# The order of all engines remade from other charges, and convolution history by 16 more projected columns

**Profile.** The page is one execution under the profiler, slowest core; times in us unless marked ns, Lnnn a source line. Parts: engine busy times, 40 slices in busy tenths (PEclk is TensorE's granted clock), DMA queues, the critical chain, the costliest instruction groups (busy, mean ns, idle before and its releaser), DMA issues.

```text
span 2914.9 us, 53779 instructions; the slowest of 8 cores (2882.3 to 2914.9 us)
## 1 busy us (share of the span) xinstructions
PE 2041.0 (70%) x18464; PEld 1398.8 (48%) x18464; DVE 2149.9 (74%) x1811; ACT 1762.4 (60%) x3012; POOL 463.2 (16%) x870
## 2 busy tenths in 40 slices
PE   5324536455365878977978877968868679767869
PEld 3212213233242655744654644745644556546757
DVE  3478757577697687998897998897999899880020
ACT  2447745666455867667768677668688477660222
POOL 1131101121111211111111110211111111101211
PEclk8557757777676988988988998979989889879889
DMA  7786657798894896766896775877756756536556
GB/s 145 168 215 186 183 141 187 184 244 244 235 237 143 262 286 210 239 204 167 242 280 192 221 215 152 250 233 213 218 165 194 236 170 219 171 109 203 194 183 210
DMA packets 330397, 593.98 MB, mean 204 GB/s; under 512 B 57082, under 2 KB 200890, under 8 KB 330130
## 3 DMA queue, kind: packets, MB, share of 16 engines
q0 software_dynamic: 104096, 361.42, 41.7%
q1 hardware_dynamic: 226036, 229.13, 29.1%
HBM read 420.18 MB, written 70.42 MB: 168 GB/s over the span
## 4 chain that ended last, share of the span: by engine, by line
PE 39%; DMA 19%; ACT 17%; SPq 9%; issue 9%; DVE 7%; POOL 0%; ACTq 0%; DVEq 0%; POOLq 0%
PE PB L1635 16%; PE PB L1687 8%; ACT dA L1310 7%; DMA xh<-hist 3%; PE PB L1726 3%; PE FB L1504 3%; DMA d_win<-fw 2%; SPq L475 2%; DMA DXR<-DX 2%; DVE U L927 2%; DMA fxn<-d_xs 2%; DMA x<-xh 2%; ACT L1310 2%; SPq L541 2%; SPq L458 1%
## 5 line engine op out<-in xcount | busy, mean ns | idle before, releaser
L927 DVE TENSOR_TENSOR_SCAN U<-dA,U 128x3088 bf16<-128x3088 f32 (+1 forms) x192 | 1128.0, 5875 | 146.7 <-ACT dA L1310 146.4
L1310 ACT ACTIVATE dA<-DXR,cst_sb 128x384 f32<-128x384 f32 (+1 forms) x1536 | 742.2, 567 | 151.7 <-DVE U L927 65.7
L1635 PE MATMUL PB<-wp_sb,hT 128*128 128x256 bf16 x5120 | 613.2, 279 | 64.7 <-DMA hT<-d_yg 40.8
L1687 PE MATMUL PB<-xnP,wp_sb 128*128 128x384 bf16 (+1 forms) x3072 | 538.9, 323 | 61.5 <-ACT hT L1404 60.8
L1635 PEld LDWEIGHTS PB<-wp_sb,hT 128*128 128x128 bf16 x5120 | 510.0, 100 | 146.9 <-issue 76.6
L1687 PEld LDWEIGHTS PB<-xnP,wp_sb 128*128 128x128 bf16 x3072 | 311.6, 102 | 238.0 <-issue 100.6
L739 POOL DMA_DIRECT2D wp_sb<-d_wp x392 | 207.3, 529 | 1264.1 <-PE PB L1687 691.7
L911 DVE TENSOR_TENSOR U<-DXR,bcB_sb 128x3072 bf16<-128x3072 bf16 (+1 forms) x192 | 301.8, 1575 | 104.4 <-DMA DXR<-DX 94.8
L1504 PE MATMUL FB<-fxn,fw 128*128 128x384 bf16 (+1 forms) x1280 | 274.9, 370 | 76.6 <-ACT xs L1264 56.6
L943 DVE TENSOR_TENSOR U<-U,bcC_sb 128x3072 bf16<-128x3072 bf16 (+1 forms) x192 | 302.2, 1574 | 0.2
L1093 DVE TENSOR_TENSOR XR<-XR,PB 128x512 f32<-128x512 f32 x96 | 64.8, 680 | 265.1 <-PE PB L1642 264.7
(11 more groups left out here) (157 smaller groups left out, 2136.6 us busy)
## 6 DMA issues: line engine op xcount, KB each, us to landing
wp_sb<-d_wp POOLq DMA_DIRECT2D x392, 512.0 KB, 5.2
DXR<-DX SPq DMA_DIRECT2D x256, 288.0 KB, 6.2
fw<-d_win POOLq DMA_DIRECT2D x160, 256.0 KB, 4.8
wp_sb<-d_qv POOLq DMA_DIRECT2D x60, 512.0 KB, 5.5
x<-xh SPq DMA_DIRECT2D x256, 99.0 KB, 4.1
DXR<-DX SPq DMA_DIRECT2D x128, 192.0 KB, 4.5
wp_sb<-wp POOLq DMA_DIRECT2D x40, 512.0 KB, 13.2
d_wp<-wp_sb POOLq DMA_DIRECT2D x40, 512.0 KB, 11.7
```

Of the source, the lines that this page charges most:

```text
L927: ve.tensor_tensor_scan(out=u, data0=dA[:, p % 2, 0:8 * (T + 2)], data1=u, initial=0.0, op0=ALU.mult, op1=ALU.add).then_inc(*at("scan", p))
L1310: a = ac.activation(out=seg(dA, p % 2, T)[:, 4 * h + j, 2:T + 2], in_=DXR[:, p % 3, h, 0:T], func=AF.Exp, scale=Aq[:, col:col + 1])
L1635: m = te.matmul(out=PB[:, b, q2 * 256:(q2 + 1) * 256], lhsT=lhs(pc * 8 + kk, j), rhs=w[:, kk * 256:(kk + 1) * 256], start=(pc == 0 and kk ...
L1687: m = te.matmul(out=PB[:, b + i, 0:T], lhsT=w[:, i * 1024 + c * 128:i * 1024 + (c + 1) * 128], rhs=xnP[:, c, 0:T], start=(c == 0), stop=False)
```

**Starting point.**

| what | value |
|---|---|
| three runs | 3048.67, 2926.72, 3035.17 us; median 3035.17 |
| profiled execution's own time | 2916.49 us |
| its span (slowest of 8 cores; the others from 2882.3) | 2914.9 us |
| PE, DVE, ACT, POOL busy | 70%, 74%, 60%, 16% |
| mean granted TensorE clock of the eight cores | 0.826 to 0.831 |
| chain that ended last, by engine | PE 39%, DMA 19%, ACT 17%, SPq 9%, issue 9%, DVE 7% |
| of it, lines the diff touches | DMA xh<-hist 3%, PE FB L1504 3%, SPq L475 2%, DMA x<-xh 2%, SPq L458 1% |

**Computes.**

```python
x = x + mamba(layernorm(x))      # W_in 1024 -> 4096, causal convolution of 15 taps on 2048 channels,
                                 # selective scan with 16 states, gate, W_out
x = x + ffn(layernorm(x))        # 1024 -> 4096 -> 1024, GELU, plus low-rank terms from x
x = x + block_attention(layernorm(x))   # blocks of 64 tokens, 16 heads
x = x + ffn(layernorm(x))        # the same weights
...
xz = einsum('bld,ed->ble', xn, W_in) + b_in
xin, z = xz[..., :ED], xz[..., ED:]
xc = pad(xin, K - 1 on the left of time)          # K = 15
xc = silu(depthwise_conv(xc, conv_w) + conv_b)
```

**Modification.** Two things change. First, history: the normalised and transposed input `fxb` gets 16 columns in front, which VectorE copies from the end of the last chunk (`fxh`), the 16 x tiles of chunks 1 to 5 are projected over 16 + T columns, and one activation evicts all of them. The 80 transfers into `xh` and the 64 into `hist` go, with their waits. Second, order: the charges for transfers, the leads, margins, windows and the price of a table load are replaced, margins are by chunk, positions get a pace by chunk, and TensorE's steps are charged 1.08 of what they declare. The steps of the other parts of the kernel stay; their sequence on each engine changes.

```diff
-PIPE = {"wp": (1.75, 200), "wc": (3.4, 360), ..., "x4": (1.6, 50), ...
+PIPE = {"wp": (2.012, 200), "wc": (4.0, 430), ..., "x4": (1.84, 50), ...
...
-        slow = 1.0 + (90.0 if ring else 200.0) / packet
+        slow = 1.0 + pipes[3 - ring] / packet
...
+        pipes[2 + ring] = packet
-    return pipes[ring] + 2.0
+    return pipes[ring] + 2.5
...
     LEAD = {
         "SP": {
-            "S": (-170.012, -182.462, -160.622, -158.815, -145.926, -147.757),
+            "S": (-112.70822, -100.46608, -88.58846, -99.15899, -92.26711, -118.82057),
...
+    PACE = {
...
-    WINDOW = {"SP": 0.149, "POOL": 0.099, "DVE": 0.491, "ACT": 2.82, "PE": 0.197}
-    RELOAD = 0.124
+    WINDOW = {"SP": 0.0, "POOL": 3.47008, "DVE": 36.40137, "ACT": 2.10798, "PE": 0.14549}
+    RELOAD = 7.25637
...
-                lst.append(k + LEAD[e][s][k] + cum.get(k, 0.0) / max(tot[k], 1e-9))
+                lst.append(k + LEAD[e][s][k] + PACE[e][s][k] * (cum.get(k, 0.0) / max(tot[k], 1e-9)))
...
-        end = t + extra + st["dur"]
+        end = t + extra + st["dur"] * (1.08 if e == "PE" else 1.0)
...
-    fxn = sb("fxn", [128, 8, TM], BF16)
+    fxb = sb("fxn", [128, 8, 16 + TM], BF16)
-    hist = sb("hist", [128, 16, 16], BF16)
+    fxn = fxb[:, :, 16:16 + TM]
...
             def x4_load(c):
-                tails_in(c)
-                yield k, 0.4
                 sy.wait_ge(*sv("xe", k, c))
-                sy.wait_ge(*sv("tf%d" % sl, k, c))
...
-                if k < NCH - 1:
-                    sy.dma_start(out=hist[:, c, :], in_=xh[:, sl, T:T + 16]).then_inc(...)
-                yield k, 2.7
+                yield k, 2.3
...
                     sy.wait_ge(*sv("fm", k, "z", 15))
+                    if k < NCH - 1:
+                        sy.wait_ge(*sv("fxh", k))
...
-                ve.wait_ge(*sv("xe", 0, 15))
-                ve.tensor_copy(out=hist[:, :, :], in_=XH0[:, :, 256:272]).then_inc(*at("azero", 4))
+            if k < NCH - 1:
+                ve.wait_ge(*sv("fm", k, "x", 15))
+                ve.tensor_copy(out=fxb[:, :, 0:16], in_=fxb[:, :, T:T + 16]).then_inc(*at("fxh", k))
+                yield k, 0.2
...
-                ac.activation(out=xh[:, c % 2, 16:16 + T], in_=FB[:, fb_u(k, "x", c), 0:T], func=AF.Identity,
+                ac.activation(out=xh[:, c % 2, 0:16 + T], in_=FB[:, fb_u(k, "x", c), 0:16 + T], func=AF.Identity,
                               bias=bev[:, c:c + 1]).then_inc(*at("xe", k, c))
...
+                    if kind == "x":
+                        dst, src = FB[:, bank((k, kind, c)), 0:16 + T], fxb[:, :, 0:16 + T]
...
-                    m = te.matmul(out=dst, lhsT=w[:, q * 128:(q + 1) * 128], rhs=fxn[:, q, 0:T],
+                    m = te.matmul(out=dst, lhsT=w[:, q * 128:(q + 1) * 128], rhs=src[:, q, :],
```

More of the change, by code:

```diff
@@ L59, in sv @@
         return self.sems[name], (self.known.get((name,) + key, 1) if self.known is not None else 1)
[L63 to L68, removed]
+PIPE = {"wp": (2.012, 200), "wc": (4.0, 430), "wt": (2.2, 260), "xc": (1.955, 200), "fc": (1.955, 200),
+        "ws": (0.977, 200), "wsx": (0.977, 200), "cws": (1.955, 52), "fw": (0.977, 200), "cw": (0.517, 200),
+        "cc": (1.15, 150), "cs": (0.517, 150), "rp": (2.3, 115), "x4": (1.84, 50), "th": (0.115, 10),
+        "tf": (0.115, 10), "xst": (0.46, 45), "xss": (0.805, 85), "zss": (0.402, 30), "xl": (0.805, 85),
+        "zl": (0.402, 30), "xrl": (3.22, 45), "bcB": (1.61, 45), "bcC": (1.61, 45), "ys": (0.46, 45), "dg": (0.31, 30),
+        "dgs": (2.3, 30), "zs": (3.45, 10), "yt": (3.335, 45), "fx": (1.897, 200), "xr": (1.897, 200),
+        "xo": (1.897, 200)}
 def landing(gives, end, pipes, ring):
@@ L91, in plan_order @@
         "SP": {
-            "F": (60.464, 54.38, 72.42, 59.245, 78.464, 34.276),
-            "S": (-170.012, -182.462, -160.622, -158.815, -145.926, -147.757),
-            "P": (59.859, 53.641, 45.346, 16.662, 76.796, 51.16),
+            "F": (-35.10427, -29.50467, -31.94715, -49.7931, -12.14617, -55.40035),
+            "S": (-112.70822, -100.46608, -88.58846, -99.15899, -92.26711, -118.82057),
+            "P": (-61.13597, -73.91268, -38.78298, -53.19069, -35.00327, -38.89392),
         },
@@ L96, in plan_order @@
         "POOL": {
-            "F": (-59.409, -74.843, -59.852, -60.138, -79.337, -79.983),
-            "P": (-106.981, -98.201, -92.384, -91.762, -96.187, -92.123),
+            "F": (-36.09279, -59.08601, -53.61581, -60.69055, -65.05899, -68.81507),
+            "P": (-115.19896, -96.05518, -68.15591, -125.00334, -103.86724, -95.69221),
         },
         "DVE": {
-            "F": (32.243, 30.655, 53.118, 39.134, 61.239, 42.143),
-            "S": (63.285, 85.599, 67.222, 72.526, 84.04, 89.438),
@@ L103, in plan_order @@
-            "P": (19.924, 28.934, 36.098, 20.972, 28.98, 11.487),
+            "F": (-42.01745, -27.80269, -9.46332, -32.73768, -19.98238, -19.5953),
+            "S": (104.28828, 96.38748, 51.67314, 103.36194, 111.00299, 95.41334),
+            "P": (43.45887, 45.58805, 42.30135, 27.00821, 30.78933, 13.57852),
         },
         "ACT": {
-            "F": (-11.631, -15.585, -2.092, -32.026, 9.554, -13.735),
-            "S": (170.046, 158.275, 174.953, 157.738, 186.439, 175.607),
-            "P": (-33.501, -37.69, -31.42, -34.806, -33.443, -28.206),
+            "F": (39.80204, 30.28561, 58.31909, 20.16703, 38.818, 22.39757),
@@ L109, in plan_order @@
+            "S": (128.28264, 119.44247, 131.26157, 110.68311, 125.15598, 119.02467),
+            "P": (-64.83563, -69.56797, -78.08683, -110.6713, -51.3075, -83.47727),
         },
         "PE": {
-            "F": (-70.163, -80.125, -25.699, -74.919, -61.837, -76.36),
-            "S": (-93.071, -110.083, -120.66, -129.018, -109.262, -126.995),
-            "P": (-86.957, -93.354, -100.919, -101.311, -91.637, -88.38),
+            "F": (-78.44231, -46.71531, -24.50315, -65.53904, -71.21398, -49.17376),
@@ new lines, in plan_order @@
+            "S": (-140.82678, -138.26549, -178.47177, -140.93503, -136.17706, -159.58289),
+            "P": (-83.70287, -90.15078, -69.46457, -98.73676, -87.57993, -98.44919),
+        },
+    }
+    PACE = {
+        "SP": {
+            "F": (0.1, 2.41169, 4.28636, 2.21322, 2.82069, 0.96263),
+            "S": (0.73403, 0.75881, 0.55474, 0.48833, 0.34575, 1.19693),
+            "P": (0.27493, 0.24389, 1.46184, 4.02082, 1.94913, 3.72185),
+        },
+        "POOL": {
+            "F": (2.96958, 0.65402, 0.1, 2.8842, 0.53696, 0.2803),
+            "P": (0.98032, 1.58978, 0.93666, 1.25309, 2.79428, 1.36604),
+        },
+        "DVE": {
+            "F": (0.10023, 2.50352, 1.57001, 2.56676, 0.37871, 1.89409),
+            "S": (0.1, 0.1, 1.5307, 2.37115, 3.06481, 4.71666),
+            "P": (0.92331, 0.54654, 2.05163, 1.84348, 0.10934, 2.11675),
+        },
+        "ACT": {
+            "F": (0.1573, 2.664, 2.36665, 5.62601, 0.1, 1.61136),
+            "S": (3.5447, 3.18171, 0.1509, 6.14459, 0.1, 2.7156),
+            "P": (1.30403, 3.49004, 0.2562, 1.5433, 1.52774, 1.64035),
+        },
+        "PE": {
+            "F": (0.34333, 3.73691, 1.79704, 2.60695, 2.15443, 1.01586),
+            "S": (0.45616, 2.52925, 0.40755, 0.1, 1.18601, 4.53546),
+            "P": (3.7737, 2.7753, 1.17514, 0.43338, 1.71237, 0.10888),
@@ L116, in plan_order @@
     MARGIN = {
[L117 to L121, removed]
-    }
-    WINDOW = {"SP": 0.149, "POOL": 0.099, "DVE": 0.491, "ACT": 2.82, "PE": 0.197}
-    RELOAD = 0.124
+        "SP": {
+            "F": (0.0, 0.0, 0.0, 0.0, 0.0, 0.92202),
+            "S": (0.0, 0.0, 0.0, 0.51305, 0.0, 0.0),
+            "P": (1.91424, 0.96196, 0.0, 0.0, 3.2516, 0.0),
+        },
+        "POOL": {
+            "F": (0.0, 6.12056, 0.0, 0.0, 1.37823, 1.48624),
+            "P": (2.06836, 0.0, 0.0, 0.0, 3.2821, 0.0),
+        },
+        "DVE": {
+            "F": (0.0, 1.57885, 0.0, 0.0, 0.0, 0.0),
+            "S": (0.0, 0.0, 0.0, 0.0, 0.0, 0.0),
+            "P": (0.0, 0.0, 0.0, 0.0, 0.0, 0.0),
+        },
+        "ACT": {
+            "F": (0.0, 0.0, 0.0, 0.29721, 0.0, 0.0),
+            "S": (0.92604, 0.0, 0.0, 0.0, 0.0, 0.0),
+            "P": (0.0, 0.29922, 0.0, 0.0, 0.0, 0.0),
+        },
+        "PE": {
+            "F": (0.0, 0.0, 0.0, 0.0, 1.16851, 0.0),
+            "S": (0.0, 0.07525, 0.0, 0.078, 0.05776, 0.0),
+            "P": (0.0, 0.0, 0.0, 0.0, 0.0, 0.0),
+        },
+    }
+    WINDOW = {"SP": 0.0, "POOL": 3.47008, "DVE": 36.40137, "ACT": 2.10798, "PE": 0.14549}
+    RELOAD = 7.25637
     pos = {}
@@ L142, in plan_order @@
     order = {e: [] for e in steps}
-    pipes = [0.0, 0.0]
+    pipes = [0.0, 0.0, 50.0, 200.0]
     todo = sum(len(steps[e][s]) for e in steps for s in steps[e])
@@ L159, in plan_order @@
                         break
-                    if when[n] > 0.0 and when[n] + MARGIN[e][s] > t:
-                        t = when[n] + MARGIN[e][s]
+                    if when[n] > 0.0 and when[n] + MARGIN[e][s][st["k"]] > t:
```

(20 more changed lines are left out.)

**Effect.** Run time went down by 0.67%.

| | before | after |
|---|---|---|
| lowest of nine runs each | 2917.44 us | 2896.59 us |
| profiled execution's own time | 2916.49 us | 2906.27 us |
| ratio of after to before | | 0.9933, 95% interval 0.9904 to 0.9962 |
| the same in a second series, another chip | | 0.9928, 0.9900 to 0.9956 |

The medians of all runs (3035.17 and 2907.73 us) aren't comparable: in some executions the cores of one die have a lower clock and take longer, whichever the kernel, and the ratios leave those out. The kernel is 0.7% faster, some 20 us, where 60 us were forecast.

What follows compares the result with a forecast made beforehand. Stream order and waits, no single engine, were taken to bound the kernel where the change acts. 2916 - 35 - 15 - 10 + 5 - 15 gave about 2846 us, taken as 2855 us, range 2785 to 2975.

Steps and rivals of the forecast that it cites:

- That the kernel gets faster, by the waits of the stretch to 830 us: Stretch from 450 to 830 us: order of streams and waits bounds it; 2855 us expected, faster by over 2% at 0.55.
- 35 us of them, and 15 us for the shorter pieces after 830 us: History landings: 35 us saved of four early chain pieces totalling 53 us, plus 15 us from shorter later pieces.
- 10 us of the queue: SyncE's queue: 81 us of small issues spared, of which 10 us counted because the chain passes through it only partly.
- 5 us for what was added: Whole kernel: 5 us added in the sum; 640 matmuls with 16 more columns, under 10 us of PE, and five DVE copies.
- 15 us gained there: Transfer-bound early stretch: new order starts weight loads and x tiles earlier, gaining 15 us, spread 50 us either way.
- That no engine bounds the kernel: Whole kernel: no single engine bounds it; where the change acts, the order of streams and waits between them does.
- The chance of slower, from stalls in the full stretches: Full stretches: new leads and 36 us DVE window delay scans or FFN evictions, PE share falls a tenth; 2990 us, chance 0.17.

**Why the forecast missed.**

**The main cause.** The gain of 0.7% is the history's alone. With the small transfers gone and the old sequence of every engine held, the kernel took 0.9890 of before (0.9861 to 0.9919); with the new sequence and the old history, whose loads had to be given places in it by hand, it took 1.0067 (1.0029 to 1.0104); with both changes 0.9933. The history gives 1.1 to 1.3%, the new sequence takes up to 0.7% with the old history. With the new history it gains nothing that the runs show: 0.9933 and, in a second series, 0.9928 against 0.9890, a difference of 0.4% whose sign the intervals, which overlap, leave open. The forecast had 60 us and held over 2% the likeliest; some 20 us came.

**That the kernel gets faster, by the waits of the stretch to 830 us:** right in direction. There the chain went through the landing of history. With the small transfers gone and the old sequence held, TensorE's wait for the input of the convolution in 440 to 1030 us fell from 75 to 55 us (medians of eight cores), and the output stream P (output projection, FFNs, attention) was done 13 us earlier at chunk 0 and 21 us at chunk 1. Doubling the transfers cost 1.15% (0.62 to 1.69): against none of them, P was 44 us later at chunk 0 and 52 us at the end, which shows the same cost from the other side.

**"35 us of them, and 15 us for the shorter pieces after 830 us", and 10 us of the queue:** this is the first step that failed, by size. It set 60 us for the history less 5 us for what was added; the measured worth is some 32 us (1.1% of 2936 us). Four pieces of the chain make 53 us, but a piece is what ended last, not what is saved. Behind them stood the next transfer of the same row, `x<-xh`: in the chain of 440 to 1030 us 59 us of history went, and `x<-xh` rose from 41 to 77 us (medians of eight cores). The forecast did discount for this, from 53 to 35 us, and by too little. Of the 15 us after 830 us at most 8 show: the lead of P grew from 13 us at chunk 0 to 21 at chunk 1, and was 17 us at the end. And SyncE's freed 81 us became idle time: all its waits together rose from 1678 us before to 1788 us with the history alone, and to 1783 us with both changes.

**"15 us gained there" by the new order:** this is the second step that failed: nothing was gained. The forecast was that the heavier charges start weight loads and x tiles earlier, and a part of it came: TensorE's wait for the input of the convolution in 440 to 1030 us fell further, from 55 us with the old sequence to 20 with the new, both with the new history. But its wait for VectorE's part of the scan rose from 34 to 94 us, and with the old history the new sequence raised it alike, from 33 to 91 (medians of eight cores). In the new sequence 5, 11 and 13 more steps of the scan (medians) stand before the P steps of chunks 0, 1 and 2 on VectorE, and 2 more on TensorE. So the last scan of chunk 1 comes 36 us earlier (906 against 942 us), while the output stream of chunk 0 ends at 1032 us as before; with the old sequence and the new history it ended at 1019 us. P goes through its chunks in a row, and scans that are ready earlier wait for it. That these steps of the scan are what held P there is read from sequence and waits; no run moved them alone.

**That no engine bounds the kernel:** half right. With an eighth of the large matmuls of P left out TensorE's busy time fell by 105 us and the time by 2.2% (65 us), and all that the traces show of it came after chunk 1's P was done at 1464 us. So the later half hangs on P on TensorE, where neither part of the change has anything to give. The Trainium skill ("Perfetto Trace Analysis", Optimization Strategy) says that the most contended engine can differ between regimes of one kernel, and that gaps are to be looked for within the regime of interest. The traces agree that the stretches differ: the cut of matmuls brought P forward by 4 us up to the end of chunk 1 and by 45 us up to the end (2856 against 2901 us), the removal of the history by 21 us up to the end of chunk 1 and by nothing more after it.

**The chance of slower, from stalls in the full stretches:** the forecast gave this 0.17, by way of the new leads and the choice window of 36 us on VectorE. The new order did cost, but early and not there. PE's busy time from 1250 to 1670 us was 349 us after and 352 before, and from the end of P at chunk 0 to its end at chunk 5 the changed kernel took 1857 us, against 1865 with the old sequence and the new history.

**What the small transfers cost.** They move 4 KB each; without them 0.6 of 594 MB went, and 20,740 of 330,397 packets. Their landings took 1.7 us at the least, 4.5 in the median and 17.1 at the most (the slowest core, whole run), so it is the wait and not the bytes that cost. The Trainium skill ("DMA: Bandwidth & Descriptors", Latency and other measured facts) speaks of a fixed cost of about 2 us for a transfer. The quickest landing here, 1.7 us, lies a little below that, the median is over twice and the longest over eight times as much.

**What stays open.** Whether the new sequence is a little worse than the old one on the new history or equal to it isn't settled. Nor was it tried what holds P before 1032 us when the history doesn't; fresh weights are loaded and stored in that time, and no run took them away.

**What to carry to other kernels.**

A share of the chain is not what a removal gives; ask what stands next in the same row, and count only what brings the stream forward that carries the end. Here that was a little over a third of the 87 us that 3% of the span comes to. Look at more than the slowest core, too: the chain gave the history 88 us there and 44 to 103 us on the others, and the wait that went was 38 us there and 20 in the median. Where an order is made by rules fitted to one set of steps, removing steps changes the whole sequence: the same edit was worth 0.989 with the sequence held and 1.010 with the old rules applied anew, so a comparison of an edit needs the sequence held, and an edit under such rules needs them fitted again. When a stream moves forward, look at whether it is the one that the next stage waits for, and when a wait gets shorter, at which wait of the same engine got longer.

**What was not expected of the hardware.**

Leaving out an eighth of P's large matmuls took TensorE's busy time down by 105 us where the groups had promised 144: the mean of the remaining ones rose a little, from 279 to 280 ns for those of 256 columns and from 323 to 330 ns for those of up to 384. The mean granted clock of its cores was 0.810 to 0.819, where the kernel before had 0.822 to 0.838 on the same chip. Here an engine with less to do was granted less clock. That this is what made the matmuls longer and gave part of the cut back fits, and was not tested by itself.
